# A decoder layer whose batches are prepared in pairs, with matmuls without readers in the prologue and the tail

**Profile.** The page is one execution under the profiler, slowest core; times in us unless marked ns, Lnnn a source line. Parts: engine busy times, 40 slices in busy tenths (PEclk is TensorE's granted clock), DMA queues, the critical chain, the costliest instruction groups (busy, mean ns, idle before and its releaser), DMA issues.

```text
span 813.4 us, 20265 instructions
## 1 busy us (share of the span) xinstructions
PE 765.5 (94%) x8253; PEld 583.2 (72%) x8253; DVE 619.9 (76%) x1263; ACT 495.4 (61%) x1028; POOL 53.9 (7%) x114
## 2 busy tenths in 40 slices
PE   5998999999999999999999999999999999996797
PEld 4764777777777777777777777777777767644586
DVE  3355979797979797979797979797979796428833
ACT  2323777777777777777777777777777778504141
POOL 3000000001010101010101010101010000002300
PEclk9999999999999999999999999999999999998599
DMA  6302081203030303020202030302020200010000
GB/s 175 79 3 66 2 220 57 69 1 69 2 69 2 69 2 69 2 69 2 69 1 69 2 69 2 69 2 69 2 40 2 40 2 2 4 27 1 1 1 24
DMA packets 59667, 30.96 MB, mean 38 GB/s; under 512 B 50959, under 2 KB 55303, under 8 KB 59480
## 3 DMA queue, kind: packets, MB, share of 16 engines
q1 hardware_dynamic: 58796, 29.53, 15.7%
q10 hardware_dynamic: 780, 0.15, 0.1%
HBM read 16.16 MB, written 0.46 MB: 20 GB/s over the span
## 4 chain that ended last, share of the span: by engine, by line
PE 83%; DVE 13%; issue 1%; DMA 1%; ACT 1%; POOL 0%; SPq 0%; DVEq 0%
PE bank L596 9%; PE bank L575 9%; PE bank L597 8%; PE bank L598 8%; PE bank L615 7%; PE bank L617 6%; PE bank L616 6%; DVE mx L1189 5%; PE bank L543 3%; PE bank L533 3%; PE bank L786 3%; PE bank L626 2%; PE bank L539 2%; DVE plo L1203 2%; PE bank L562 1%; PE bank L561 1%
## 5 line engine op out<-in xcount | busy, mean ns | idle before, releaser
L999 ACT ACTIVATE prob<-bank 125x512 f32<-125x512 f32 (+1 forms) x384 | 208.9, 544 | 157.6 <-PE bank L598 153.4
L1203 DVE TENSOR_TENSOR plo<-prob,phi 125x512 f16<-125x512 f32 (+1 forms) x384 | 236.2, 617 | 69.1 <-ACT phi L1001 66.0
L1189 DVE TENSOR_REDUCE mx<-bank 128x1 f32<-128x500 f32 x336 | 217.8, 673 | 9.8 <-PE bank L575 7.9
L1001 ACT ACTIVATE phi<-bank 125x512 f16<-125x512 f32 (+1 forms) x384 | 207.1, 539 | 0.0
L615 PE MATMUL bank<-cs,phi 125*128 125x97 f16 x1344 | 204.9, 208 | 1.0 <-DVE plo L1203 0.5
L617 PE MATMUL bank<-cs,plo 125*128 125x97 f16 x1344 | 203.7, 207 | 0.0
L616 PE MATMUL bank<-cs,phi 125*128 125x96 f16 x1344 | 203.1, 206 | 0.0
L616 PEld LDWEIGHTS bank<-cs,phi 125*128 125x128 f16 x1344 | 131.6, 98 | 34.1 <-issue 0.3
L615 PEld LDWEIGHTS bank<-cs,phi 125*128 125x128 f16 x1344 | 131.7, 98 | 26.2 <-DVE plo L1203 3.8
L596 PE MATMUL bank<-qhi,cT 97*125 97x512 f16 (+1 forms) x384 | 142.4, 371 | 0.6 <-ACT qhi L938 0.4
L597 PE MATMUL bank<-qlo,cT 96*125 96x512 f16 (+1 forms) x384 | 136.8, 356 | 0.0
(11 more groups left out here) (198 smaller groups left out, 989.9 us busy)
## 6 DMA issues: line engine op xcount, KB each, us to landing
cf<-in_ctx SPq DMA_DIRECT2D x16, 562.5 KB
fc<-in_L_ffn_fc2s SPq DMA_DIRECT2D x1, 2048.0 KB, 17.5
wkv<-in_L_xattn_Wkv SPq DMA_DIRECT2D x1, 768.0 KB, 9.3
wq<-in_L_xattn_Wq SPq DMA_DIRECT2D x1, 512.0 KB, 6.5
wproj<-in_L_xattn_Wproj SPq DMA_DIRECT2D x1, 512.0 KB, 19.1
cT<-cs SPq DMA_TRANSPOSE x32, 4.1
xin<-in_x SPq DMA_DIRECT2D x1, 448.0 KB
x1p<-x SPq DMA_DIRECT2D x2, 224.0 KB
```

The costliest lines, as they stand in the source:

```text
L999: act.activation(prob[i % 3][:, 0:HW[g]], src, ACT.Exp).then_inc(prob_ready, 1)
L1001: act.activation(phi[i % 3][:, 0:HW[g]], src, ACT.Exp).then_inc(phi_ready, 1)
L1189: dve.tensor_reduce(mx[:, j // GROUPS, j % GROUPS:j % GROUPS + 1], mx_bank(h, j)[:, 0:GW], X, ALU.max).then_inc(mx_done, 1)
L1203: dve.tensor_tensor(plo[i % 3][:, 0:HW[g]], prob[i % 3][:, 0:HW[g]], phi[i % 3][:, 0:HW[g]], ALU.subtract).then_inc(plo_ready, 1)
```

**Old kernel.**

- median of three runs: 817.6 us
- the profiled execution: 815.12 us
- its span in the trace: 813.4 us
- busy: PE (TensorE matmul): 765.5 us, 94%
- busy: DVE (VectorE): 619.9 us, 76%
- busy: ACT (ScalarE): 495.4 us, 61%
- busy: POOL (GpSimd): 53.9 us, 7%
- chain that ended last, by engine: PE 83%, DVE 13%

**Computes.**

```python
# x: [16, 56, 128]; ctx_768: [16, 1500, 96]; 16 heads everywhere
qkv = layernorm(x) @ W_qkv + b_qkv                       # heads of width 8
attn = softmax(einsum('bqhe,bkhe->bqhk', q, k)) / sqrt(128)
x = x + einsum('bihv,bvhd->bihd', attn, v).reshape(16, 56, 128) @ W_out + b_out

q = (layernorm(x) @ Wq)                                  # heads of width 64
k, v = split(ctx_768 @ Wkv)
x = x + (softmax(q @ k.T * 64 ** -0.5) @ v) @ Wproj + bproj

y = layernorm(x)
scores = (tanh(y @ gate_w.T) + 1) / 2                    # 896 tokens, 8 experts
vals, idx = top_k(scores.T, 112)                         # each expert takes 112 tokens
out = x + (y + scatter_add(expert_ffn(layernorm(y[idx])) * vals))
```

**Change tried.** Two batches share one preparation: their tokens stand in two slots of 64 partitions, so that the layer norms, projections, transposes, weighted sums and query products run once for both. The block-diagonal queries are placed by 32 small transfers from SyncE's queue per pair, in two half-precision parts, where VectorE wrote them with a mask; the scores of the self-attention become three half-precision products for each of the two batches. The context is transposed on TensorE, in three groups of eight transposes that ScalarE copies out, where two DMA transposes did it. The steps have new places among the half-chunks, one table for even and one for odd batches. The order of the prologue changes: the input of the first pair comes first, and the bias of v goes through W_out into the output bias. Matmuls whose results nobody reads stand at the start of the kernel (22), before and in the search rounds (10 and 4 in each of 7), before the selection sums (5) and before the gathering (12).

```diff
+        PE_STEPS = [{'c1': (0, 'a'), 'c2': (2, 'a'), 'xT': (3, 'b'), 'qkv': (4, 'b'), 'S0': (9, 'b'), 'S1': (10, 'b'), 'PT0': (14, 'b'), 'PT1': (16, 'a'), 'PV': (17, 'b'), 'aoT': (18, 'b'), 'y': (19, 'b'), 'c0': (23, 'a')}, {'c1': (1, 'a'), 'c2': (3, 'a'), 'x1T': (0, 'b'), 'q0': (2, 'b'), 'q1': (5, 'a'), 'q2': (7, 'a'), 'q3': (14, 'b'), 'c0': (21, 'b')}]
+        ACT_STEPS = [{'c1': 0, 'c2': 1, 'xT': 3, 'qkv': 4, 'exp': 13, 'cs': 13, 'PT0': 14, 'PT1': 16, 'aoT': 18, 'c0': 23}, {'c1': 1, 'c2': 3, 'x1T': 0, 'q0': 2, 'q1': 4, 'q2': 7, 'q3': 14, 'cs': 12, 'c0': 21}]
+        DVE_STEPS = [{'stats1': 1, 'norm1': 1, 'qkv': 5, 'S0': 9, 'S1': 11, 'cs0': 17, 'cs1': 15, 'PV': 17, 'y': 20, 'norm2': 23}, {'x1T': 0, 'q0': 2, 'q1': 5, 'q2': 10, 'q3': 14, 'cs0': 13, 'cs1': 16}]
...
+            def place_queries(q):
+
+                sp.wait_ge(qkv_ready, q + 1)
+                if q == 0:
+                    sp.wait_ge(pads_ready, 5)
+                else:
+                    sp.wait_ge(es_ready, 2 * q)
+                for k in range(H):
+                    c = slice(k * DH, (k + 1) * DH)
+                    for a in range(2):
+                        sp.dma_start(qblk[c, a, :, k, :], qs[c, a, :, 0:N]).then_inc(q_placed, 16)
+
+            place_queries(0)
...
-                for k in range(2):
-                    sp.dma_start_transpose(cT[b % 3][:, k, :, :], cs[b % 3][:, k, :, :].rearrange("p c e -> p (c e)")
-                                           ).then_inc(turned[b % 3], 16)
...
                 elif name == "qkv":
-                    pe.wait_ge(xT_ready, count(p, h, 1, 1))
-                    pe.matmul(m[:, 0:N], wqkv[:, 0:C], xT[:, :], start=True, stop=True)
-                    pe.matmul(m[:, N:2 * N], wqkv[:, C:2 * C], xT[:, :], start=True, stop=True)
-                    ins = pe.matmul(m[0:N, P:2 * P], xT[:, :], wqkv[:, 2 * C:3 * C], start=True, stop=True)
-                elif name == "S":
-                    pe.wait_ge(qkv_ready, count(p, h, 1, 1))
-                    q = qblk[:, :, :].rearrange("c h n -> c (h n)")
+                    pe.wait_ge(xT_ready, q + 1)
+                    pe.matmul(m[:, 0:P], wqkv[:, 0:C], xT[:, :], start=True, stop=True)
+                    pe.matmul(m[:, P:2 * P], wqkv[:, C:2 * C], xT[:, :], start=True, stop=True)
+                    ins = pe.matmul(m[:, 2 * P:3 * P], xT[:, :], wqkv[:, 2 * C:3 * C], start=True, stop=True)
+                elif name in ("S0", "S1"):
+                    h = int(name[1])
+                    pe.wait_ge(q_placed, 2 * H * 16 * (q + 1))
+                    hi, lo = (qblk[:, a, h, :, :].rearrange("c k n -> c (k n)") for a in range(2))
+                    keys = slice(h * SLOT, h * SLOT + N)
                     for t in range(TILES):
-                        ins = pe.matmul(m[:, t * N:(t + 1) * N], q[:, t * P:(t + 1) * P], kT[:, :],
-                                        start=True, stop=True)
+                        o, rows = m[:, t * N:(t + 1) * N], slice(t * P, (t + 1) * P)
+                        pe.matmul(o, hi[:, rows], kT[0][:, keys], start=True, stop=False)
+                        pe.matmul(o, hi[:, rows], kT[1][:, keys], start=False, stop=False)
+                        ins = pe.matmul(o, lo[:, rows], kT[0][:, keys], start=False, stop=True)
                 elif name in ("PT0", "PT1"):
-                    pe.wait_ge(ep_ready, count(p, h, 1, 1))
+                    pe.wait_ge(ep_ready, q + 1)
                     first = 0 if name == "PT0" else 4
                     for t in range(first, min(first + 4, TILES)):
-                        ins = pe.transpose(m[0:N, (t - first) * P:(t - first + 1) * P], ep[:, t, :], ident[:, :])
+                        ins = pe.transpose(m[:, (t - first) * P:(t - first + 1) * P],
+                                           ep[:, t, :, :].rearrange("r b n -> r (b n)"), ident[:, :])
...
+                    w = 2 * (DH + 1)
                     for k in range(H):
-                        ins = pe.matmul(m[0:N, k * (DH + 1):(k + 1) * (DH + 1)], aT[:, k * N:(k + 1) * N],
-                                        v[:, k, :], start=True, stop=True)
+                        ins = pe.matmul(m[0:N, k * w:(k + 1) * w], aT[:, k * N:(k + 1) * N],
+                                        v[:, k, :, :].rearrange("n b d -> n (b d)"), start=True, stop=True)
...
+                elif name in ("c0", "c1", "c2"):
+
+                    k = int(name[1])
+                    if k == 0:
+                        pe.wait_ge(cslo_ready, 2 * (q + 1))
+                    m16 = m[:, :].bitcast(F16).rearrange("p (a j k) -> p a j k", a=2, k=P)
+                    for j in range(GB):
+                        for a in range(2):
+                            ins = pe.transpose(m16[0:E, a, j, 0:KP], cs[q % 3][0:KP, a, GB * k + j, 0:E],
+                                               ident16[0:KP, 0:KP])
                 else:
 
-                    pe.wait_ge(x1Tlo_ready, count(p, h, 1, 1))
-                    first = 0 if name == "q0" else H // 2
-                    for k in range(H // 2):
-                        o = m[0:E, k * N:(k + 1) * N]
-                        pe.matmul(o, Mhi[:, first + k, :], x1Thi[:, :], start=True, stop=False)
-                        pe.matmul(o, Mhi[:, first + k, :], x1Tlo[:, :], start=False, stop=False)
-                        ins = pe.matmul(o, Mlo[:, first + k, :], x1Thi[:, :], start=False, stop=True)
-                ins.then_inc(misc_full[stage(name)[0]], 1)
-
-            def maximum(p, h, j):
+                    pe.wait_ge(x1Tlo_ready, q + 1)
+                    first = QH * int(name[1])
+                    for k in range(QH):
+                        o = m[0:E, 2 * k * N:2 * (k + 1) * N]
+                        pe.matmul(o, Mhi[:, first + k, :], x1Thi[:, :, 0:N], start=True, stop=False)
+                        pe.matmul(o, Mhi[:, first + k, :], x1Tlo[:, :, 0:N], start=False, stop=False)
+                        ins = pe.matmul(o, Mlo[:, first + k, :], x1Thi[:, :, 0:N], start=False, stop=True)
+                ins.then_inc(misc_full[PLACE[name, q][0]], 1)
...
+            pe.wait_ge(warm_ready, 1)
+            for _ in range(22):
+                pe.matmul(SC[1][:, :], phi[0][:, 0:P], phi[0][:, :], start=True, stop=True)
...
+            def keep_warm(m, count):
+
+                for _ in range(count):
+                    pe.matmul(m[0:E, 0:4 * E], Mhi[:, 0, :], Mhi[:, 0:4, :], start=True, stop=True)
...
+            keep_warm(bank[5], 10)
             g = EARLY_GROUPS
             for r in range(ROUNDS):
                 pe.wait_ge(f_dve, FLAG[r])
...
                 for _ in range(SEARCH_GROUPS[r]):
                     turn_weights(g)
                     g += 1
+                keep_warm(bank[5], 4)
...
+            keep_warm(bank[0], 5)
             pe.wait_ge(f_dve, SEL)
...
+            keep_warm(bank[5], 12)
             pe.wait_ge(f_pool, 10)
             pe.wait_ge(f_dve, V2)
             pe.wait_ge(f_act, GT0)
...
+                elif name == "qkv":
+                    act.activation(qs[:, 0, :, :].rearrange("c b n -> c (b n)"), m[:, 0:P], ACT.Identity, bias=bq[:, 0:1])
+                    act.activation(kT[0][:, :], m[:, P:2 * P], ACT.Identity, bias=bk[:, 0:1])
+                    for h in range(2):
+                        n = slice(h * SLOT, h * SLOT + N)
+                        ins = copy(v[n, :, h, 0:DH], m[n, 2 * P:3 * P].rearrange("n (k d) -> n k d", d=DH))
+                    ins.then_inc(v_ready, 1)
...
+                elif name in ("c0", "c1", "c2"):
+                    k = int(name[1])
+                    copy(cT[q % 2][0:E, :, k * GB:(k + 1) * GB, 0:KP],
+                         m[0:E, :].bitcast(F16).rearrange("e (a j k) -> e a j k", a=2, k=P)[:, :, :, 0:KP]).then_inc(
+                             cT_ready, 1)
...
-                    dve.scalar_tensor_tensor(qblk[:, :, :], bc(m[:, 0:N], [C, H, N], 1), bq[:, 0:1],
-                                             bc(headmask[:, :], [C, H, N], 2), ALU.add, ALU.mult)
-                    dve.tensor_scalar(kT[:, :], m[:, N:2 * N], bk[:, 0:1], None, ALU.add)
...
+                    dve.scalar_tensor_tensor(qs[:, 1, :, :].rearrange("c b n -> c (b n)"), m[:, 0:P], bq[:, 0:1],
+                                             qs[:, 0, :, :].rearrange("c b n -> c (b n)"), ALU.add, ALU.subtract)
+                    dve.scalar_tensor_tensor(kT[1][:, :], m[:, P:2 * P], bk[:, 0:1], kT[0][:, :], ALU.add,
+                                             ALU.subtract).then_inc(qkv_ready, 1)
```

More of the change, by code:

```diff
@@ L55, in decoder_layer @@
     HALF = T // 2
+    PAIRS = B // 2
+    SLOT = 64
+    QG = 4
+    QH = H // QG
     ctx = ExitStack()
@@ L140, in decoder_layer @@
[L140 to L149, removed]
+        xin = early("xin", [P, PAIRS, C])
+        st = [early(f"st{k}", [P, 6]) for k in range(2)]
@@ new lines, in decoder_layer @@
+        mv = [early(f"mv{k}", [P, 2]) for k in range(2)]
```

(303 more changed lines are left out.)

469 lines of the change are left out of this document (196 added, 273 removed).

**Predicted.** TensorE was taken to set the pace of the batches. From 817.6 us, savings of 31 (pairing), 11 (prologue) and 4 (tail) gave 771 us; 14 us for the query transfers made it 785 us, range 764 to 808.

**After the run.** Run time went up by 16.2%.

The changed kernel took 949.0 us (median of four runs, 946.39 to 951.08) against 816.7 us before: 1.162 times the time, with a 95% interval of 1.157 to 1.167. It is 132 us slower, where 785 us were forecast. The profiled execution took 949.88 us, its span is 948.2 us.

What follows compares the result with a forecast made beforehand.

Steps and rivals of the forecast that it cites:

- What bounds the kernel: Batches but the last: TensorE sets the pace, busy 39.84 of 40.70 us; work leaving its queue shortens a batch, waits lengthen it.
- The work that pairing saves: Preparation per pair: 16 us falls to about 9 us, context transposes add 2.6 us; net 4.4 us, 31 us over seven pairs.
- The price of the transfers: Placing a pair's queries: 32 issues at 0.29 us, about 9.3 us and a landing; charged 2 us a pair, 14 us in all.
- the worst case: Each placing issue takes 0.46 us, like the stores at the end: 14.7 us plus landing, TensorE waiting 9 us a pair.
- the low price: Placing transfers on SyncE's queue: 0.29 us for each short issue.
- The room in front of the scores: Between projections and scores: some five half-chunks, 7 us, for the placing transfers.
- The prologue: Before the batches: matmuls without readers lift TensorE's half pace, but VectorE bounds the first maxima; 11 us saved.
- The tail: Transposes and gathers behind the search: keeping TensorE's pace saves about 4 us.
- The other side: Query placing: 0.46 us issues make TensorE wait 63 us in all, time about 834 us; chance of slower 0.09.

**Why the prediction was wrong.**

The main cause of the 132 us is the placing of the queries. Each pair of batches has 32 small transfers from SBUF to SBUF on SyncE's queue; each holds the queue for 0.73 us, so a pair's take 23.4 us, and TensorE, which stood 94% busy before, waits for them eight times, 163.5 us in all. With the placing taken from the queue and given to VectorE, and all else of the change left as it is, the kernel took 792.6 us, faster than before by 2.8%. With half as many transfers and the same bytes it took 852.6 us.

- *What bounds the kernel.* The prediction said that TensorE sets the pace, so that what leaves its queue shortens a batch and what it waits for lengthens it. The second half held: a pair with a wait of 20.8 us is 17.6 us longer than before. The first held in part: with VectorE placing the queries TensorE had 4.5 us less to do a pair, and the pair was 2.7 us shorter, for TensorE then waited more for VectorE.
- *The work that pairing saves.* The prediction had 4.4 us a pair. With VectorE placing the queries TensorE's busy time in a pair is 75.19 us, against 79.68 us in two batches before: 4.5 us less. In the changed kernel a pair takes 99.0 us, 78.2 us without the wait, and by my estimate some 1.8 us of that are matmuls at half pace behind the wait (TensorE is busy for 76.95 us in such a pair); against 81.4 us that is a saving of about 5 us. The size of this term was right, though no run has it free of both the wait and VectorE's products: with these, four of 1.08 us a pair, 2.8 us remained.
- *The price of the transfers.* This is the step that failed. The prediction priced an issue at 0.29 us, from a load from HBM, took 0.46 us, from the stores to HBM, as the worst case, and charged 2 us of waiting a pair. (By its own sum, with the landing of 1.3 us that its worst case holds, the low price gives 3.6 us: 9.3 + 1.3 - 7.) An issue took 0.73 us, and the wait was 20.8 us. The trace of before held a row of the right kind: the two transfers that bring x1 into its other layout, the only plain ones there from SBUF to SBUF, took 1.88 us together, 0.94 us each (the row of SyncE's timeline stands below). With 32 transfers of the same bytes read from HBM an issue took 0.34 us, and with transfers from SBUF of as few pieces and half the bytes 0.67 us, so the low price belonged to another source.

```profile
709.83 1.88 SPq L401 DMA_DIRECT2D x1p<-x  x2
```

- *The room in front of the scores.* The prediction gave the transfers the 7 us between the projections and the scores. That distance was right, 6.8 us in the trace, from 493.17 us to 499.95 us, but not all of it is the transfers': the first issue started 2.8 us into it, when ScalarE and VectorE had formed both parts of the queries, and 4 us were left. So at 0.73 us an issue the prediction's own sum would still have been 3 us a pair short (23.4 + 1.3 - 7 = 17.7 us of waiting). With the transfers read from HBM at 0.34 us each TensorE still waited about 8 us a pair, and the kernel took 846.0 us, slower than before.
- *The prologue.* The prediction counted seven pairs and left out the first, whose transfers stand in the prologue: there the wait was 18.7 us, and the first weighing moved from 74.3 to 89.9 us. The 11 us that it hoped for there did not come either. With the placing given to VectorE the first weighing started at 73.65 us, 0.65 us earlier than before. The matmuls without readers raise the pace at the start (from one pair of projection matmuls to the next it is 0.29 us with them and 0.43 us without), but from 14 us to the first weighing the granted clock stands at about 0.5 again, and VectorE's 21 maxima take 0.67 us each there, as they do in the batches at full clock.
- *The tail.* The prediction had 4 us from keeping the pace; the changed kernel's tail is 2.0 us shorter. Leaving out all matmuls without readers, in prologue and tail, cost 3.0 us, 1.6 of it in the tail. In the search the eight transposes keep their pace, 1.07 us in each of the first four rounds where they took up to 1.95 us before, but the longest rounds take 2.27 us in both kernels, for TensorE waits in each for VectorE's flag.
- *The other side.* The strongest way to a slower kernel was named, and it is what happened, though larger: 834 us by a wait of 9 us a pair. It was 20.8 us a pair.

By parts, the prediction had -11 us for the prologue, -17 us for the batches (-31 and +14) and -4 us for the tail; the traces have +15.6, +121.1 and -2.0 us.

The Trainium skill, "DMA: Bandwidth & Descriptors", section "Rules for kernel authors", advises to coalesce many small transfers into one. The runs agree: joining two and two took 96.4 us off.

**What to carry to other kernels.**

Price a transfer by a row of the same kind, source and destination alike, and multiply by the number of issues: here SyncE's queue issued them one after the other, at 0.67 to 0.73 us each with one row per partition as with four. Then hold the sum against the distance in the trace from the step that releases the first issue to the step that waits for the last, and count every place where it occurs, the prologue too. (Issuing from several queues was not tried here.) A change whose total is far off can hold a part that pays: with the transfers taken out, the rest of the change made the kernel 2.8% faster.

**What the runs showed of the hardware.**

- An issue on SyncE's queue of 8 partitions x 2 rows x 112 bytes took 0.73 us from SBUF to SBUF; with 4 rows per partition it took 0.73 us as well, and with one row 0.67 us. From HBM to SBUF an issue of 8 partitions x 224 bytes in one piece took 0.34 us. The pitch was even from the first of 32 issues on, 0.73 to 0.74 us, which gives no sign that the queue was held up by what it had sent before. Why the source in SBUF costs more was not found.
- The scores began about 1.2 us after the last of the 32 issues had ended, so nearly all of the wait was issuing. The Trainium skill, "Perfetto Trace Analysis", section "DMA Instruction — HWDGE (DVE, Sync)", says that the time which a profile gives a DMA instruction is the sequencer's, and that the movement of the data is not in it. The trace agrees: the chain shows the last landing as a piece of its own, 1.73 us from the start of the last issue.
- After a wait of 20.8 us TensorE's granted clock was 0.50 for some 5 us, and then 0.99.
